# Softmax stage of a macaron layer: one-bank places for the maximum scores, the turned maximum copied by VectorE, and TensorE's order given by a table

**Profile.** One profiled execution on the slowest core, in us unless ns is written; L12 is line 12 of the kernel. 1 busy time (PEld: TensorE's weight loads), 2 busy tenths in 40 slices (PEclk: granted clock), 3 DMA queues, 4 the chain that ended last, 5 costly groups with the idle time before them and its releaser, 6 DMA issues. The chain is left out here.

```text
span 1549.0 us, 30903 instructions
## 1 busy us (share of the span) xinstructions
PE 1272.5 (82%) x8756; PEld 891.3 (58%) x8757; DVE 1013.5 (65%) x2045; ACT 785.0 (51%) x1981; POOL 537.8 (35%) x713
## 2 busy tenths in 40 slices
PE   2728999899698478898897999888786269998998
PEld 1518999799587123333332333333273159997998
DVE  6594555499787867676765666665187855554787
ACT  2524656333265036666665666666655336564333
POOL 1554443255245011222221221112244554443354
PEclk9558999899799579999998999999898569999999
DMA  6503334122544943333443233300216213333233
GB/s 188 169 0 103 123 122 122 56 74 74 167 145 175 117 53 42 43 43 49 56 55 52 31 53 43 42 2 3 70 50 186 62 57 125 122 122 92 83 112 106
DMA packets 94693, 131.34 MB, mean 85 GB/s; under 512 B 15040, under 2 KB 79488, under 8 KB 94592
## 3 DMA queue, kind: packets, MB, share of 16 engines
q1 hardware_dynamic: 73088, 85.97, 24.9%
q0 software_dynamic: 13056, 35.67, 8.2%
q10 hardware_dynamic: 8448, 8.39, 1.6%
HBM read 81.35 MB, written 48.23 MB: 84 GB/s over the span
## 5 line engine op out<-in xcount | busy, mean ns | idle before, releaser
L1499 DVE TENSOR_REDUCE s_MX<-s_ps_a 128x2 f32<-128x1024 f32 (+3 forms) x336 | 350.1, 1069 | 141.1 <-PE s_ps_a L1574 137.8
L1475 ACT ACTIVATE s_PR<-s_ps_b 128x512 f32<-128x512 f32 (+3 forms) x768 | 341.2, 494 | 186.1 <-PE s_ps_b L1597 179.8
L1597 PE MATMUL s_ps_b<-s_QO,s_KO 99*128 99x512 bf16 (+3 forms) x768 | 219.0, 332 | 20.7 <-issue 12.1
L1574 PE MATMUL s_ps_a<-s_KO,s_QO 96*128 96x512 bf16 (+3 forms) x768 | 193.2, 346 | 6.3 <-DVE s_MX L1499 5.9
L604 POOL DMA_INDIRECT f_XG<-xn_scratch,f_tok_u x144 | 136.5, 948 | 166.8 <-PE f_ps_x L701 155.1
L1597 PEld LDWEIGHTS s_ps_b<-s_QO,s_KO 99*128 99x128 bf16 x768 | 71.7, 97 | 198.1 <-ACT s_PR L1475 136.0
L811 POOL DMA_INDIRECT f_YG<-y_scratch,f_slots_u x128 | 121.2, 946 | 151.2 <-DVE X L886 95.6
L1443 POOL TENSOR_SCALAR_AFFINE_SELECT s_PR<-s_PR 128x256 f32<-128x256 f32 x256 | 102.2, 406 | 192.7 <-ACT s_PR L1475 187.7
L1612 PE MATMUL s_ps_o<-s_PR,s_VG 128*17 128x512 f32 (+3 forms) x1536 | 162.5, 495 | 6.3 <-POOL s_PR L1443 6.3
L657 DVE TENSOR_TENSOR f_xl<-f_ps_x,f_xh 128x256 fp32r<-128x256 f32 x144 | 61.1, 424 | 97.2 <-ACT f_xh L629 89.6
L844 ACT ACTIVATE f_SG<-f_ps_u 128x176 f32<-128x176 f32 x128 | 40.5, 318 | 144.0 <-PE f_ps_u L948 137.8
(11 more groups left out here) (205 smaller groups left out, 3092.8 us busy)
## 6 DMA issues: line engine op xcount, KB each, us to landing
y_scratch<-f_YS SPq DMA_DIRECT2D x144, 128.0 KB, 1.7
qk_scratch<-p_QK SPq DMA_DIRECT2D x32, 384.0 KB, 2.6
s_QO<-qk_scratch SPq DMA_DIRECT2D x96, 128.0 KB, 7.1
s_KO<-qk_scratch SPq DMA_DIRECT2D x96, 128.0 KB, 7.7
xn_scratch<-f_XN ACTq DMA_DIRECT2D x16, 512.0 KB, 3.2
f_stage<-in_w_up SPq DMA_DIRECT2D x20, 352.0 KB
X<-in_x SPq DMA_DIRECT2D x4, 1024.0 KB, 9.5
x_scratch<-X SPq DMA_DIRECT2D x1, 4096.0 KB
```

The source lines that it names most:

```text
L1475: nc.scalar.activation(PR[:, u // 2 % SLOTS, u % 2, 0:W - lo], ps_b[u % RING][:, lo:W], ACT.Exp, scale=SCALE).then_inc(exp_done, 1)
L1499: nc.vector.tensor_reduce(MX[:, hp:hp + heads, :, i, s].rearrange("p h c -> p c h"), scores, AX.X, ALU.max).then_inc(slot_read, 1)
L1574: last = nc.tensor.matmul(banks[c][:, at:at + keys], QO[k][0:R, h, i * P:(i + 1) * P], KO[k][0:R, h, s * W:s * W + keys], start=not diagon ...
L1597: nc.tensor.matmul(ps_b[u % RING][:, lo:W], KO[k][0:RM, h, i * P:(i + 1) * P], QO[k][0:RM, h, hf * W + lo:(hf + 1) * W], start=True, stop= ...
```

**Old kernel.**

- time, median of 3 runs: 1541.4 us (1536.81 to 1543.74)
- the profiled execution: 1551.05 us, span 1549.0 us
- TensorE busy in the span: 1272.5 us (82%)
- VectorE busy: 1013.5 us (65%)
- ScalarE busy: 785.0 us (51%)
- GpSimd busy: 537.8 us (35%)
- softmax stage, first to last unit of pass A: 521.4 to 1071.9 us

**Reference program.**

```python
scores = jnp.einsum('bqhe,bkhe->bhqk', q, k) * scale
causal = jnp.tril(jnp.ones((l, l), dtype=bool))
scores = jnp.where(causal[None, None], scores, -jnp.inf)
attn = jax.nn.softmax(scores, axis=-1)
out = jnp.einsum('bhqk,bkhe->bqhe', attn, v)
```

**Patch.** Pass A gets four places of one bank each instead of two of two banks, so a unit has at most 512 scores per row, and there are 38 units a group instead of 21. VectorE copies the turned maximum to SBUF (`NMT`), and GpSimd makes all three parts of it. Where units of pass A, value steps, copies and turns stand among the 48 heads of pass B is written in tables; the last two value steps of a group and the copy of its second half stand in the next group. Each group's operands are loaded three groups ahead instead of four, one DMA after each value step, instead of twelve in a row.

```diff
-            wide = min(W // keys, 2)
-            A_UNITS += [(i, s, hp, wide, keys) for hp in range(0, 2, wide)]
-
-    RING = 3
-    HALVES = 2
-    while (len(A_UNITS) + HALVES + 1) % 2:
-        at = max(n for n, unit in enumerate(A_UNITS) if unit[3] > 1)
-        i, s, hp, heads, keys = A_UNITS[at]
-        A_UNITS[at:at + 1] = [(i, s, hp, 1, keys), (i, s, hp + 1, heads - 1, keys)]
+            wide = W // keys
+            A_UNITS += [(i, s, h, min(wide, GH - h), keys) for h in range(0, GH, wide)]
     NA = len(A_UNITS)
-    a_cost = [heads * keys + 64 for _, _, _, heads, keys in A_UNITS]
-    AHEAD = next(v for v in range(NA) if sum(a_cost[:v]) * 3 >= sum(a_cost))
-
-    beside = [(1, v) for v in range(AHEAD, NA)] + [(2, v) for v in range(AHEAD)]
-    b_cost = [GH * (min(W, (hf + 1) * W - i * P)) for hf, i in B_STEPS]
-    A_BESIDE = [[] for _ in B_STEPS]
-    gone = 0
-    for one in beside:
-        step = next(n for n in range(NB) if gone * sum(b_cost) < sum(b_cost[:n + 1]) * sum(a_cost))
-        A_BESIDE[step].append(one)
-        gone += a_cost[one[1]]
-
-    MAX_T = 1 + max(n for n in range(NB) if (1, NA - 1) in A_BESIDE[n])
-    OUT_T = MAX_T - 1
-    USES = []
-    for n in range(NB):
-        beside = [("a",) + one for one in A_BESIDE[n]]
-        USES += beside[:1]
-        if n == 1:
-            USES.append(("out", -1, 1))
-        if n == OUT_T:
-            USES.append(("out", 0, 0))
-        if n == MAX_T:
-            USES.append(("max", 1, 0))
-        USES += beside[1:]
+
+
+    A_AFTER = ((0, 1, 0, 1), (1, 1, 1, 1), (0, 0, 3, 0), (1, 0, 1, 1), (1, 0, 1, 0), (1, 0, 2, 2),
+               (0, 1, 1, 2), (0, 2, 0, 1), (1, 0, 1, 0), (1, 2, 1, 0), (1, 1, 1, 1), (0, 1, 1, 0))
+    V_AFTER = ((0, 0, 2, 0), (0, 0, 0, 1), (0, 0, 0, 1), (0, 0, 0, 0), (0, 0, 0, 2), (0, 0, 0, 0),
+               (1, 0, 0, 0), (0, 0, 0, 2), (0, 0, 0, 0), (0, 0, 0, 0), (3, 0, 0, 0), (0, 0, 0, 0))
+    V_LATE = 2
+    OUT_0, OUT_1, MAX_AT = (7, 1), (1, 1), (9, 0)
+    COPY_0, COPY_1 = (5, 1), (0, 2)
+    MAX_N = MAX_AT[0]
+    UNITS = [(n, h) for n in range(NB) for h in range(GH)]
+    AHEAD = NA - 27
+    a_order = [(1, v) for v in range(AHEAD, NA)] + [(2, v) for v in range(AHEAD)]
+    v_order = [(1, n) for n in range(NB - V_LATE, NB)] + [(0, n) for n in range(NB - V_LATE)]
+    A_AT, V_AT, USES = {}, {}, []
+    for n, h in UNITS:
+        A_AT[n, h], a_order = a_order[:A_AFTER[n][h]], a_order[A_AFTER[n][h]:]
+        V_AT[n, h], v_order = v_order[:V_AFTER[n][h]], v_order[V_AFTER[n][h]:]
+        USES += [("out", -1, 1)] * ((n, h) == OUT_1) + [("out", 0, 0)] * ((n, h) == OUT_0)
+        USES += [("max", 1, 0)] * ((n, h) == MAX_AT) + [("a",) + one for one in A_AT[n, h]]
     NU = len(USES)
     FIRST = NA + 1 + AHEAD
-
-    def slot_use(g, what, ahead, index=0):
+    SLOTS_A = 4
...
+        NMT = sb("NMT", [GH * NQ, P])
+        NMR = sb("NMR", [GH * NQ, P])
...
-        ps_a = [ps(f"ps_a{i}", [P, 2, W]) for i in range(2)]
+        zero_b = sb("zero_b", [P, GH, P], BF16)
+        neg = sb("neg", [P, GH, P], BF16)
+        ps_a = [ps(f"ps_a{i}", [P, W]) for i in range(SLOTS_A)]
...
         @block.sync
...
+                part, (q, kk) = n // 2, PAIRS[n // 2]
+                operand, src, at = (QO[k], q, 0) if n % 2 == 0 else (KO[k], kk, GF)
+                sp.dma_start(operand[part * HD:(part + 1) * HD, :, :].rearrange("e (h c) l -> e h c l", h=2),
+                             qk_dram[g // G, g % G, src, at:at + GF, :]
+                             .rearrange("(h e c) l -> e h c l", h=2, c=2)).then_inc(operands[k], 16)
...
-            for g in range(4):
-                load(g)
+            for g in range(3):
+                for n in range(NB):
+                    load(g, n)
             place_max(0)
             for g in range(NG):
-                if g + 1 < NG:
-                    place_max(g + 1)
-                if g + 4 < NG:
-                    load(g + 4)
+                for n in range(NB):
+                    if g + 3 < NG:
+
+                        if NB * g + n > 0:
+                            sp.wait_ge(pv_done, NB * g + n)
+                        load(g + 3, n)
+                    if n == MAX_N and g + 1 < NG:
+                        place_max(g + 1)
...
+            def split_max(g):
+
+                pool.wait_ge(slot_read, max_slot(g, g % 4)[0] + 1)
+                if g >= 1:
+                    pool.wait_ge(max_rows[(g - 1) % 4], PLACE * ((g - 1) // 4 + 1))
+                nc.gpsimd.tensor_copy(NMS[:, 0, :], NMT[:, :]).then_inc(max1_done, 1)
+                pool.wait_ge(max1_done, g + 1)
+                nc.gpsimd.tensor_tensor(NMR[:, :], NMT[:, :], NMS[:, 0, :], ALU.subtract).then_inc(rest_done, 1)
+                pool.wait_ge(rest_done, g + 1)
                 nc.gpsimd.tensor_copy(NMS[:, 1, :], NMR[:, :]).then_inc(max2_done, 1)
                 pool.wait_ge(max2_done, g + 1)
                 nc.gpsimd.tensor_tensor(NMS[:, 2, :], NMR[:, :], NMS[:, 1, :], ALU.subtract).then_inc(max3_done, 1)
...
         @block.scalar
-            def max_high(g, k):
-                act.wait_ge(maxT_done, g + 1)
-                if since(g, 1):
-
-                    p, pk = turn(g, k, 1)
-                    act.wait_ge(max_rows[pk], PLACE * (quarter(p, pk) + 1))
-                nc.scalar.activation(NMS[:, 0, :], ps_a[max_slot(g)[1]][0:GH * NQ, 0, 0:P],
-                                     ACT.Copy).then_inc(max1_done, 1)
...
+                for n, h in UNITS:
+                    hf, i = B_STEPS[n]
                     lo = max(0, i * P - hf * W)
-                    for h in range(GH):
-                        u = GH * n + h
-                        act.wait_ge(b_done, GH * NB * g + u + 1)
-                        if h == 0 and (n >= SLOTS // 2 or since(g, 1)):
-                            act.wait_ge(pv_done, NB * g + n + 1 - SLOTS // 2)
-                        nc.scalar.activation(PR[:, u // 2 % SLOTS, u % 2, 0:W - lo], ps_b[u % RING][:, lo:W], ACT.Exp,
-                                             scale=SCALE).then_inc(exp_done, 1)
-                    if n == 4:
+                    u = GH * n + h
+                    act.wait_ge(b_done, GH * NB * g + u + 1)
+                    if h == 0 and (n >= SLOTS // 2 or since(g, 1)):
+                        act.wait_ge(pv_done, NB * g + n + 1 - SLOTS // 2)
+                    nc.scalar.activation(PR[:, u // 2 % SLOTS, u % 2, 0:W - lo], ps_b[u % RING][:, lo:W], ACT.Exp,
+                                         scale=SCALE).then_inc(exp_done, 1)
+                    if (n, h) == COPY_0:
                         copy_output(g, 0)
-                    if n == MAX_T and until(g, 1, NG):
-                        max_high(g + 1, (k + 1) % 4)
-                copy_output(g, 1)
+                    if (n, h) == COPY_1 and since(g, 1):
+                        copy_output(g - 1, 1)
+            copy_output(NG - 1, 1)
...
         @block.vector
...
+            def a_unit(g, k, v):
+                i, s, h, heads, keys = A_UNITS[v]
+                if v == 0 and since(g, 1):
+                    dve.wait_ge(max_ready, g)
+                dve.wait_ge(a_done, NA * g + v + 1)
+                _, slot = a_slot(g, k, v)
+                nc.vector.tensor_reduce(MX[:, h:h + heads, i, s],
+                                        ps_a[slot][:, 0:heads * keys].rearrange("p (h n) -> p h n", h=heads),
+                                        AX.X, ALU.max).then_inc(slot_read, 1)
...
-            def max_low(g):
-                dve.wait_ge(max1_done, g + 1)
-                nc.vector.tensor_tensor(NMR[:, :], ps_a[max_slot(g)[1]][0:GH * NQ, 0, 0:P], NMS[:, 0, :],
-                                        ALU.subtract).then_inc(slot_read, 1)
+            def copy_max(g, k):
+                dve.wait_ge(maxT_done, g + 1)
+                if since(g, 1):
+                    dve.wait_ge(max3_done, g)
+                nc.vector.tensor_copy(NMT[:, :], ps_a[max_slot(g, k)[1]][0:GH * NQ, 0:P]).then_inc(slot_read, 1)
...
         @block.tensor
...
+            def a_unit(g, k, v):
+
+                i, s, h0, heads, keys = A_UNITS[v]
+                diagonal = s == i // 4
+                q, slot = a_slot(g, k, v)
+                if v == 0:
+                    pe.wait_ge(operands[k], LOAD * (quarter(g, k) + 1))
+                if not isinstance(g, int) or q >= SLOTS_A:
+                    pe.wait_ge(slot_read, q + 1 - SLOTS_A)
+                if diagonal:
+
+                    scores = ps_a[slot][:, 0:heads * keys].rearrange("p (h n) -> p h n", h=heads)
+                    nc.tensor.matmul(scores[:, :, keys - P:keys], identb[:, :], neg[:, 0:heads, :],
+                                     start=True, stop=False, skip_group_check=True)
+                for h in range(h0, h0 + heads):
+                    at = (h - h0) * keys
+                    last = nc.tensor.matmul(ps_a[slot][:, at:at + keys], QO[k][0:R, h, i * P:(i + 1) * P],
```

(240 more changed lines are left out.)

6 lines of the change are left out of this document (removed).

**Predicted.** It took TensorE, running in a fixed order, as nearest to the bound; about 2 us back in each of 16 groups, 32 us, gave 1541 - 32 = 1509 us, 1480 to 1546 eight times in ten; faster 0.74.

**Effect.** New time over old: 0.956, so faster.

The changed kernel takes 1473.7 us (1468.74 to 1478.45, 4 runs) against 1542.57 us for the kernel before: ratio 0.956, 95% interval 0.9516 to 0.9604.

What follows compares the result with a forecast made beforehand.

Steps and rivals of the forecast that it cites:

- TensorE's waits at the head of its fixed order set the time, and a place that comes free after 512 elements instead of 1024 helps: Softmax stage: each wait at TensorE's head holds everything; its weight queue stood 26.7 of 320 us for a reduction freeing a place.
- About 2 us a group back, of 4.1 us without a matmul and the wider holes in the weight queue: Softmax stage, 16 groups: 55 of 480 us show no matmul, 4.1 us a group; about 2 regained, 32 us in all.
- The 35.6 us a group: Softmax stage before the change: time of one group, from nine handovers of the maximum in a stretch of 320 us.
- The start of the stage: Softmax stage before its first exponential: the prediction gave no term or size for it.
- Removing the handshake with ScalarE gives part of it: Turned maximum: VectorE's wait for ScalarE's copy, 19.6 us in 320 us, is removed; part of about 2 us a group.
- Value steps moved behind the next group's first scores give part of it: Group's end: last two value steps moved, so the mask (7.7 us in 320) isn't waited for; part of 2 us a group.
- The strongest way to the other side, the maximum's rows sent late: Next group's first score waits for rows sent after the ninth value step: net 1.5 us a group, 1565 us; slower 0.15.
- VectorE's 17 more reductions cost 2.6 us a group, off the path: Pass A: 38 reductions for 21 add 2.6 us to 23.7, giving 26.3 of 35.6 us a group, off the path.
- the 0.15 us that single durations give: VectorE's reductions: about 150 ns fixed each, from 1222 ns for 1024 elements and 688 for 512.

**Why the prediction was right in direction and half the size.**

**The main cause is the four one-bank places.** Put alone into the kernel before, they brought it from 1541.6 to 1482.8 us; taken out of the changed kernel alone, they gave 39 us back (1473.7 to 1512.4). TensorE runs in a fixed order, and a matmul that may not yet write its place stops everything behind it. The Trainium skill, "TensorE: Matmul & The Clock Gate", Step-by-step: what each phase is for, says that only weight loads are pulled ahead while the matmuls stay in program order; the trace agrees, with the weights of the score at 757.55 us loaded at 757.39, and no score started during the 0.66 and 0.72 us below. The kernel before, around the turned output and maximum (start us, us, what, idle before and its releaser):

```profile
752.39 0.38 PE L1597 MATMUL s_ps_b<-s_QO,s_KO 99*128 99x512 bf16 x1
752.61 0.60 PE L1622 MATMUL s_ps_a<-ident,s_OS 128*128 128x128 f32 x4
753.87 0.39 PE L1568 MATMUL s_ps_a<-s_neg,s_identb 128*128 128x256 bf16 x2 [0.66 <-DVE s_MX L1499]
...
754.74 0.60 ACT L1475 ACTIVATE s_PR<-s_ps_b 128x512 f32<-128x512 f32 x1 [1.34 <-PE s_ps_b L1597]
...
756.88 0.10 PEld L1597 LDWEIGHTS s_ps_b<-s_QO,s_KO 99*128 99x128 bf16 x1 [0.85 <-ACT s_PR L1475]
...
757.77 0.27 PE L1583 MATMUL s_ps_a<-ident,s_NM 128*32 128x128 f32 x1
758.76 0.28 PE L1568 MATMUL s_ps_a<-s_neg,s_identb 128*128 128x128 bf16 x2 [0.72 <-DVE s_MX L1499]
```

The turned output (one bank) and the turned maximum (128 columns) each took one of only two places, and with the other still being read the next unit stood. With four places in the kernel before, the same kind of stretch runs on without such a hole. (That run also had 22 masking matmuls a group instead of 26 and two tiles for VectorE's reciprocals instead of one; the slow kernel with two places of one bank, below, had both too.)

```profile
713.94 0.33 PE L1595 MATMUL s_ps_b<-s_QO,s_KO 99*128 99x384 bf16 x1
714.11 0.60 PE L1620 MATMUL s_ps_a<-ident,s_OS 128*128 128x128 f32 x4
714.54 0.39 PE L1572 MATMUL s_ps_a<-s_KO,s_QO 96*128 96x512 bf16 x1
714.77 0.33 PE L1595 MATMUL s_ps_b<-s_QO,s_KO 99*128 99x384 bf16 x1
...
720.43 0.38 PE L1595 MATMUL s_ps_b<-s_QO,s_KO 99*128 99x512 bf16 x1
720.65 0.38 PE L1572 MATMUL s_ps_a<-s_KO,s_QO 96*128 96x512 bf16 x1
```

The rows before show what followed the first hole: ScalarE stood 1.34 us for the next score, and then TensorE's weight queue 0.85 us for the exponential. So a hole can be paid twice. This fits that the weight queue's wait for exponentials fell as well, though ScalarE's work stayed as it was: 41.9 us in 640 to 820 us before, 26.7 us with the places alone, in the same 180 us and at more groups. At full clock a group took 34.5 us before (650.5 to 788.4 us for four) and 30.3 with the places alone (638.9 to 760.2 for four). The clock isn't the cause: it was 1.00 in both stretches, and 0.901 to 0.911 and 0.906 to 0.907 over the whole runs.

**The number of places brings the gain, not the smaller unit.** In the changed kernel, two places of two banks took 1512.4 us, two of one bank 1565.7, four of one bank 1473.7. Halving the unit and keeping two places costs 53 us; with the small unit, four places instead of two give 92 us. Cutting the same four banks in four instead of two is the sum of both, 39 us. Some of the 39 may be the order, which was made for 38 units and not for 20.

The steps of the prediction:

- *TensorE's waits at the head of its fixed order set the time, and a place that comes free after 512 elements instead of 1024 helps.* The waits are right, and they were the main cause. The reason given for the help is not: with two places, the smaller unit made the kernel 53 us slower. That four places instead of two let TensorE go on past one that is still being read wasn't said.
- *About 2 us a group back, of 4.1 us without a matmul and the wider holes in the weight queue.* This is the step that failed: half of the 4.1 was taken without a reason. The places alone gave 4.2 us a group, the whole change 4.7 (29.8 us a group between 598.2 and 717.4 us, against 34.5). In the four groups at full clock TensorE showed 3.6 us a group without a matmul before (14.5 in 137.9 us) and 0.7 with the places alone (2.9 in 121.3 us), so 2.9 us came back there, most of what was to be had. The other 1.3 us were under the records: a 512-column record lasts 0.38 us, but in a row the next starts 0.22 us later, as at 720.43 and 720.65 us above, so at every break up to 0.16 us of lost time lies under a record. The 35.6 us a group from which the 4.1 were worked out also hold a stretch at the lower clock (0.70 between 840 and 860 us).
- *The start of the stage.* It wasn't in the sum, and it is worth 10 us: from the first matmul of pass A to the first exponential it was 40.7 us before, 40.4 with the places alone, which kept the old loads, and 31.0 in the changed kernel. Before, four groups' operands (48 loads) were issued ahead of the first maximum, now three groups' (36). The three small DMAs of the first maximum took 13.5 us to land behind the 48 loads in the run with the places alone, and 1.8 us in the changed kernel. For the kernel before the trace has no landing of these three; they were issued from 548.3 us on, and the first score started at 561.9. The Trainium skill, "DMA: Bandwidth & Descriptors", Two DMAs through the same engine are not ordered, says that descriptors within one queue of one DMA engine start in order; a small transfer then stands behind large ones, and the 13.5 us agree. The loads weren't put back by themselves. With ScalarE's copy back the start was 30.4 us and with the old order back 31.3, so of what the places alone left out only the loads remain. The three DMAs with the places alone, then in the changed kernel (KB each, median us to landing):

```profile
s_QO<-s_NMS SPq DMA_DIRECT2D x3, 8.0 KB, 13.5
```

```profile
s_QO<-s_NMS SPq DMA_DIRECT2D x3, 8.0 KB, 1.8
```

- *Removing the handshake with ScalarE gives part of it.* Right in sign under the new order of TensorE's work: with ScalarE's copy put back the changed kernel took 1485.9 us, 12 us more, and its weight queue stood 12.9 us in 280 us for the place of the turned maximum. Under the old order it is worth less: from first to last exponential it was 486.0 us with the handshake and the old loads, 483.2 without both.
- *Value steps moved behind the next group's first scores give part of it.* Wrong in effect. With them back in their old places the time was 1475.0 us, with the whole order back 1474.5 us, against 1473.7: no difference. The order does shorten the waits for exponentials (41.2 to 21.7 us in 280 us) and for the mask (8.1 to 2.5 us), but it brings the next item, and its runs had the lower clock.
- *The strongest way to the other side, the maximum's rows sent late.* It came about: the first score of every group stood for their DMA, 18.7 us in nine groups, 2.1 us each. It was outweighed, not absent. With the old order there is no such wait; nor is there with the value steps alone put back, though the maximum is turned at the same step, but for one of 5.0 us in the whole stage. So sending the rows late doesn't bring the wait by itself; taking the value steps from in front of the first score has a part in it. That the new order gained elsewhere what it lost here is argued: a run with the rows alone sent earlier wasn't tried, and the clock is a rival. At full clock a group took 29.8 us in the changed kernel and 30.2 with the old order, but all four runs of the changed kernel had a mean granted clock of 0.898 to 0.904, those with the old order 0.904 to 0.909 and those with the value steps back 0.907 to 0.909.
- *VectorE's 17 more reductions cost 2.6 us a group, off the path.* Off the path, yes, and cheaper than said: the busy time of these reductions rose from 350.1 to 362.0 us, 0.7 us a group.

**What to carry to other kernels.**

Where one engine fills PSUM in a fixed order and another empties it, count places, not bytes: four small ones let the filling engine go past a slow reader, and past small users that take a whole place (a turned tile), where two large ones of the same total size stop it. Smaller places without more of them made it worse here. Judge the possible gain by the spacing of starts against the same instructions in a row too, and not only by the time without a busy record, which shows too little. A hand-made order is worth testing against the old rule by itself: here it moved waits, and the time stayed the same. And small transfers that the next step needs should be issued ahead of large ones that can wait.

**What the runs showed of the hardware that was not expected.**

- Reductions in a row overlap in their records. One of 512 elements lasts 684 ns, two in a row took 1.29 us, so they start 0.61 us apart; of 1024 elements 1222 ns, two in a row 2.36 us, 1.14 us apart. One split in a row thus adds 2 x 0.61 - 1.14 = 0.08 us, half of the 0.15 us that single durations give. First the changed kernel, then the kernel before:

```profile
668.10 1.29 DVE L1488 TENSOR_REDUCE s_MX<-s_ps_a 128x1 f32<-128x512 f32 x2 [0.84 <-PE s_ps_a L1555]
```

```profile
749.54 2.36 DVE L1499 TENSOR_REDUCE s_MX<-s_ps_a 128x2 f32<-128x1024 f32 x2 [0.88 <-PE s_ps_a L1574]
```

- The granted clock of the changed kernel was 0.88 to 1.00 in the slices from 720 to 960 us of its profiled execution, so part of that time was at 1.2 instead of 2.4 GHz; TensorE had been 94% to 96% busy in the two slices before. Its groups took 29.8 us each between 598.2 and 717.4 us, all at full clock, and 33.5 to 34.7 us between 747.5 and 849.2 us. With the old order it was 30.2 us at full clock (599.4 to 720.2 us) and one dip. Beyond its own rate at full clock, the changed kernel lost some 17 us between 747.5 and 973.5 us (seven groups in 225.9 us, an estimate from the 29.8), the one with the old order some 7 us (37.0 us for the group from 780.6). Such a dip also cost about 10 us in the kernel before (one group of 44.3 us, from 822.9) and 7 with the places alone (one of 37.2). These are single executions. Over whole runs the mean clock was 0.898 to 0.904 in the changed kernel's four and 0.904 to 0.909 in the four with the old order, so the clock may hide a small gain of the table; why it fell isn't shown. The second slice has the drop:

```profile
680.00:720.00 40.00, 37.65 (x288) 17.41 (x293) 32.06 (x60) 28.86 (x66) 9.65 (x24) 1.00 0.19 51
...
760.00:800.00 40.00, 35.90 (x253) 15.98 (x251) 27.42 (x50) 25.03 (x56) 9.65 (x24) 0.88 0.20 50
```
